# A graph kernel whose one-hot rows of the edge sources are made in one convolution and loaded by four

## The edit

The first convolution (`r0`) makes the one-hot rows as before, now in four buffers of two groups each, and ScalarE issues a store of each group (128 x 3584 bf16, 917,504 bytes) to a DRAM tensor behind the widening of that group; VectorE waits for a store before it writes the buffer again. The other four convolutions make none: ScalarE issues loads of the groups, three to four groups ahead, into four buffers of one group, and the widening waits for the load. Their `rb` tiles and the loads of `pick_b` into them are gone, and so are their 784 comparisons each. 224 groups are 205.5 MB, stored once and loaded four times.

```diff
@@ -150,6 +150,7 @@
         flags = dram("edge_flags", (CH, T, 3))
         coefs = dram("type_coefficients", (CH, T, 8))
         typed = dram("source_and_type", (CH, T), I32)
+        hots_d = dram("one_hot_rows_of_sources", (NBC * HG // 2, 128, 2, KT, 512), BF16)
         x_rows = dram("node_rows", (NP, D))
         x_first = dram("rows_where_runs_begin", (E, D))
         aggd = dram("agg_by_source", (8 * A7, D))
@@ -1243,9 +1244,14 @@
         c_kp, c_cr, c_run, c_tp = (Since(sem(n)) for n in ("c_kp", "c_cr", "c_run", "c_tp"))
         h_oh, h_cv, h_g, h_mk, h_sel = (Since(sem(n)) for n in ("h_oh", "h_cv", "h_pg", "h_mk", "h_sel"))
         c_gs = [[Since(x) for x in pair(n)] for n in ("c_typed_rows", "c_rows")]
+        h_ld = [Since(x) for x in l_st]
+        for x in h_ld:
+            x.base = 32 * NB0 // U0
         LOOP = dict(n=NBC, tb=TBC)
         def conv(no, name, edge, both=False):
@@ -1253,6 +1259,7 @@
             L = ExitStack()
             R = 9 if both else 8
+            make = no == 0 and not both
             Y0 = 0 if both else NG
             NSC, NTR = (6, 13) if both else (0, 6)
             index_c = src_c if both else typed
@@ -1264,15 +1271,20 @@
             run = [sb(f"{name}run{k}", [CH, D, TBC], F32, L) for k in TWO]
             turned = [sb(f"{name}turned{k}", [CH, TBC, D], F32, L) for k in TWO]
             kp = [sb(f"{name}kp{k}", [CH, D, TBC], F32, L) for k in TWO]
-            hb = [sb(f"{name}hb{k}", [128, KT, 1024], BF16, L) for k in TWO]
+            hb = [sb(f"{name}hb{k}", [128, 2 if make else 1, KT, 512], BF16, L) for k in range(4)]
             hot_ = [sb(f"{name}hot{k}", [128, KT, 512], F32R, L) for k in TWO]
             ra = [sb(f"{name}ra{k}", [128, 2048], I16, L) for k in TWO]
-            rb2 = [sb(f"{name}rb{k}", [128, 2048], I16, L) for k in TWO]
+            rb2 = [sb(f"{name}rb{k}", [128, 2048], I16, L) for k in TWO] if make else None
+            def kept(q):
+                return True
             LAG = 2 if both else 1
             mx = [dstf[0:A9 * D, 512 * k:512 * k + 512] for k in range(1 + LAG)]
             c_g = c_gs[both]
             sums_c = sums[0:E, :].rearrange("(p t) f -> p t f", p=CH)
+            KEPT = 16 * sum(kept(q) for q in TWO)
             def groups(b, more):
                 return b.count(HG, more)
@@ -1288,6 +1300,8 @@
                     return from_[some(b, NG + 16 * half, 16), :].rearrange("(a t) c -> a (t c)", a=1).to_broadcast([128, 2048])
                 def load_low(b, half):
+                    if not make:
+                        return
                     if due(n := b.on(-1).count(4 * KT, 2 * KT * half + 2 * KT)):
                         SP.wait_ge(*h_oh.at(n))
                         SP.nop(nofuse=True)
@@ -1404,12 +1418,34 @@
                 loop(PE, body, **LOOP, first=first)
             def conv_scalar():
+                def stored_rows(b, q):
+                    rows = hots_d[bass.ds(b.i * HG + (b.k * (HG // 2) + q // 2), 1), :, q % 2, :, :]
+                    return rows.rearrange("a p c e -> (a p) c e")
+                def keep_rows(b, q):
+                    if make and kept(q):
+                        S.dma_start(stored_rows(b, q), hb[q // 2][:, q % 2, :, :]).then_inc(h_ld[q // 2].sem, 16)
+                def load_rows(b, q):
+                    if q >= HG:
+                        b, q = b.on(1), q - HG
+                    if make or not kept(q) or not b.exists():
+                        return
+                    if due(n := groups(b, q - 3)):
+                        S.wait_ge(*h_cv.at(n))
+                    S.dma_start(hb[q % 4][:, 0, :, :], stored_rows(b, q)).then_inc(h_ld[q % 4].sem, 16)
                 def widen(b, q):
-                    S.wait_ge(*h_oh.at(b.count(4 * KT, KT * (q // 2) + KT)))
+                    if make or not kept(q):
+                        S.wait_ge(*h_oh.at(b.count(4 * KT, KT * (q // 2) + KT)))
+                    else:
+                        S.wait_ge(*h_ld[q % 4].at(b.count(32, 16 * (q // 4) + 16)))
                     if due(n := groups(b, q - 1)):
                         S.wait_ge(*h_g.at(n))
-                    at = 512 * (q % 2)
-                    S.activation(hot_[q % 2][:, :, :], hb[q // 2 % 2][:, :, at:at + 512], ACT.Copy).then_inc(h_cv.sem, 1)
+                    S.activation(hot_[q % 2][:, :, :], hb[q // 2 if make else q % 4][:, q % 2 if make else 0, :, :], ACT.Copy)\
+                        .then_inc(h_cv.sem, 1)
+                    keep_rows(b, q)
                 def copy_always(b, q):
                     if both:
@@ -1436,6 +1472,8 @@
                                 widen(nx, p + 1)
                         elif nx and nx.on(1).exists():
                             widen(nx.on(1), 0)
+                        if nx:
+                            load_rows(nx, p + 4)
                         if p < 3 and b:
                             copy_always(b, HG - 3 + p)
                         if p == 1 and b and b.on(-1).exists():
@@ -1446,6 +1484,8 @@
                             copy_always(nx, p - 3)
                 def first(b):
+                    for q in range(4):
+                        load_rows(b, q)
                     widen(b, 0)
                     steps(b, None)
@@ -1453,20 +1493,27 @@
                     steps(b.on(1) if b.on(1).exists() else None, b)
                 loop(S, body, **LOOP, first=first, last=turn)
+                if make:
+                    for k in range(4):
+                        S.wait_ge(*h_ld[k].at(KEPT * NBC))
             def conv_vector():
                 def one_hot(b, j, c):
                     if j > 3:
                         b, j = b.on(1), j - 4
-                    if not b.exists():
+                    if not make or not b.exists():
                         return
+                    at = 1024 * (j % 2)
                     if c == 0:
                         if j % 2 == 0:
                             V.wait_ge(*h_rb[j // 2].at(b.count(16, 16)))
-                        if due(n := groups(b, 2 * j - 2)):
+                        if due(n := groups(b, 2 * j - 6)):
                             V.wait_ge(*h_cv.at(n))
-                    V.tensor_scalar(hb[j % 2][:, c, :], rb2[j // 2][:, 1024 * (j % 2):1024 * (j % 2) + 1024], pick[:, c:c + 1], None,
-                                    ALU.is_equal).then_inc(h_oh.sem, 1)
+                        if due(n := b.count(KEPT, 0)):
+                            V.wait_ge(*h_ld[j].at(n))
+                    to, of = hb[j][:, :, c, :], rb2[j // 2][:, at:at + 1024].rearrange("p (g e) -> p g e", g=2)
+                    V.tensor_scalar(to, of, pick[:, c:c + 1], None, ALU.is_equal).then_inc(h_oh.sem, 1)
                 def one_hots(nx, p, n):
@@ -1648,12 +1695,14 @@
             conv_vector()
             for of in c_ix + c_co + c_st:
                 of.base += 16 * NBC // 2
-            for of in h_ra + h_rb:
+            for of in h_ra + make * h_rb:
                 of.base += 16 * NBC
+            for of in h_ld:
+                of.base += 32 * NBC
             for of in c_g:
                 of.base += 16 * NG * NBC // 2
             for of, per in ((c_sc, NSC), (c_pr, HG), (c_al, HG * both), (c_tr, NTR), (c_msg, 2), (c_kp, 1), (c_cr, 1), (c_run, 1),
-                            (c_tp, 1), (h_oh, 4 * KT), (h_cv, HG), (h_g, HG), (h_mk, HG), (h_sel, HG)):
+                            (c_tp, 1), (h_oh, 4 * KT * make), (h_cv, HG), (h_g, HG), (h_mk, HG), (h_sel, HG)):
                 of.base += per * NBC
             nc.all_engine_barrier()
```

## What the kernel has to compute

```python
# second network, twice (8 relations, chosen by edge_type)
x_src = x[src]
for r in range(NUM_RELATIONS):
    msg = msg + jnp.where((edge_type == r)[:, None], x_src @ W[r], 0)
agg = jax.ops.segment_sum(msg * norm[:, None], dst, num_segments=num_nodes)
...
# fourth network, three times (8 edge features and a bias)
W = (edge_attr @ ew + eb).reshape(edge_attr.shape[0], 16, 16)
msg = jnp.einsum('ei,eio->eo', x[src], W)
agg = jax.ops.segment_sum(msg, dst, num_segments=x.shape[0])
```

## Baseline

| what | before |
|---|---|
| time, median of 3 | 12305.33 us (12304.47 to 12306.59) |
| the profiled execution | 12300.82 us, span 12299.6 us |
| PE busy | 9706.4 us (79%) |
| VectorE (DVE) busy | 10562.7 us (86%) |
| ScalarE (ACT) busy | 8283.7 us (67%) |
| GpSimd (POOL) busy | 7947.9 us (65%) |
| hardware DMA queues (q1) | 1101.95 MB in 24.3% of the 16 engines' span |
| GpSimd's DMA queue (q0) | 242.28 MB in 9.9% |
| DMA in all | 1345.84 MB, 109 GB/s over the span |

### Profiler output for the unedited kernel

One profiled execution on the slowest core, in us unless ns is written; L12 is line 12 of the kernel. 1 busy time (PEld: TensorE's weight loads), 2 busy tenths in 40 slices (PEclk: granted clock), 3 DMA queues, 4 the chain that ended last, 5 costly groups with the idle time before them and its releaser, 6 DMA issues. The chain is left out here.

```text
span 12299.6 us, 163032 instructions
## 1 busy us (share of the span) xinstructions
PE 9706.4 (79%) x41851; PEld 6736.1 (55%) x41851; DVE 10562.7 (86%) x18258; ACT 8283.7 (67%) x16345; POOL 7947.9 (65%) x6242
## 2 busy tenths in 40 slices
PE   3888888888886079968995688887899589958995
PEld 1333333333332067756774577776677477747774
DVE  5999999999998978757875799996899689968996
ACT  2777777777776057746774588884677467746774
POOL 5555555555554268877886766662688668867886
PEclk6666666666666589989997899997999799979997
DMA  2444444444444232212221111110444244424442
GB/s 74 175 178 176 180 176 175 179 177 180 175 176 159 78 96 78 77 50 83 77 77 43 53 45 44 44 44 16 121 119 119 71 122 119 121 69 124 119 121 67
DMA packets 621652, 1345.84 MB, mean 109 GB/s; under 512 B 258391, under 2 KB 406638, under 8 KB 545102
## 3 DMA queue, kind: packets, MB, share of 16 engines
q1 hardware_dynamic: 420894, 1101.95, 24.3%
q0 software_dynamic: 200624, 242.28, 9.9%
HBM read 617.23 MB, written 726.45 MB: 109 GB/s over the span
## 5 line engine op out<-in xcount | busy, mean ns | idle before, releaser
L570 POOL DMA_INDIRECT h<-in_x,idx x1568 | 2081.0, 1327 | 1622.8 <-DMA efT<-in_edge_attr_t 869.4
L651 ACT ACTIVATE PX<-PX,h 128x16 f32<-128x16 f32 x12544 | 2509.6, 293 | 6.4
L600 PE MATMUL PS<-M,minus_ident 128*128 128x512 f32 x1568 | 1422.0, 1033 | 320.5 <-DVE M L685 320.5
L1853 PE MATMUL PS<-mhr,lhs 128*128 128x392 f32 x6272 | 1262.3, 357 | 229.7 <-DVE lhs L2022 229.0
L1820 POOL DMA_INDIRECT myg<-node_table,mix x784 | 1096.9, 1399 | 481.9 <-issue 244.1
L1381 PE MATMUL PS<-every_weight,dstf 112*128 112x144 f32 (+1 forms) x8960 | 1263.4, 284 | 158.2 <-DVE dstf L1482 157.8
L1381 PEld LDWEIGHTS PS<-every_weight,dstf 112*128 112x128 f32 x8960 | 1227.8, 192 | 289.4 <-DVE dstf L1482 182.7
L1918 ACT ACTIVATE mhr<-mhb 128x1568 fp32r<-128x1568 bf16 x784 | 1141.7, 1505 | 291.8 <-DVE mhb L2011 279.7
L1853 PEld LDWEIGHTS PS<-mhr,lhs 128*128 128x128 f32 x6272 | 1149.2, 193 | 318.5 <-ACT mhr L1918 256.4
L588 PE MATMUL PS<-waug,efT 17*128 17x256 f32 x6272 | 1041.7, 534 | 267.2 <-DVE e L663 245.5
L588 PEld LDWEIGHTS PS<-waug,efT 17*128 17x128 f32 x6272 | 612.0, 251 | 1002.2 <-issue 467.5
(11 more groups left out here) (422 smaller groups left out, 21859.4 us busy)
## 6 DMA issues: line engine op xcount, KB each, us to landing
softmax_maxima<-M SPq DMA_DIRECT2D x196, 1024.0 KB, 3.9
softmax_denominators<-ST SPq DMA_DIRECT2D x196, 1024.0 KB, 3.9
softmax_numerators<-ST SPq DMA_DIRECT2D x196, 1024.0 KB, 6.1
r0rb<-pick_b SPq DMA_DIRECT2D x56, 512.0 KB
r0ra<-pick_a SPq DMA_DIRECT2D x56, 512.0 KB, 3.7
r1rb<-pick_b SPq DMA_DIRECT2D x56, 512.0 KB
r1ra<-pick_a SPq DMA_DIRECT2D x56, 512.0 KB, 3.7
c0rb<-pick_b SPq DMA_DIRECT2D x56, 512.0 KB
```

Source lines behind the costliest of these rows:

```text
L570: PO.indirect_dma_start(h[b.k][:, at(q), :], None, io["x"], bass.IndirectOffsetOnAxis(ap=idx[b.k][:, q:q + 1], axis=0))\
L600: mm = PE.matmul(PS[0:CH, 4 + n, :], minus[:, :], M[b.k % 2][:, n::4, :], start=False, stop=True)
L651: act = S.activation(PX[b.k][:, 1, t, D * i:D * i + D], PX[b.k][:, 0, t, D * i:D * i + D], ACT.Copy, scale=h[b.k][:, t, i:i + 1])
L1853: mm = PE.matmul(PS[:, 6 + k, 0:A7 // 2], lhs[(G * b.k + q) % 2][:, 2 * two + r, part, :], hr[(2 * G * b.k + j) % 4][:, r, k * A7 // 2:(k ...
```

## Timing with the edit

Faster: a run takes 2.6% less time than it did.

The changed kernel takes 11990.74 us, median of 4 runs (11986.72 to 11994.64), beside 12305.96 us for the kernel before, measured with it: ratio 0.9743, 95% interval 0.9726 to 0.976, or 315 us less (309 us between the two profiled executions). The forecast was 12085 us, in a range of 11950 to 12330 us.

A forecast was written before the change was run, and what follows sets the result against it. GpSimd's gathers were full before; once shortened, TensorE would bound the kernel. Savings of 185 us in c plus 59 in r1, less about 25 for r0's stores, made 219 us: 12085 us, 8 in 10 between 11950 and 12330.

The forecast's parts named there:

- GpSimd has no free time, so the removed work pays only if the gathers get shorter: In c0, GpSimd's 24 gathers a block, with issue, make 38.2 of 38.7 us; removing comparisons pays only with shorter gathers.
- A gather waits for VectorE, comparisons included: Gathers take 0.95 us beside little VectorE work, 2.07 us starting into comparisons and a fold; read as GpSimd waiting for VectorE.
- The gather estimate of 1.1 us: With the comparisons gone, a gather was put at 1.1 us, which makes 34 us a block.
- TensorE becomes the limit, 35.3 us a block in c: With shorter gathers, TensorE's busy time sets the block: 988/28 = 35.3 us in c, 974/28 = 34.8 us in r1.
- 1.2 us a block for loads and traffic, and 25 us for the stores: New costs: 1.2 us a block for ScalarE's eight loads and their traffic; about 25 us for stores in r0.
- The estimate of the share: DMA share of a convolution with the loads, less the dropped broadcasts: 0.84, full but not over.
- 38.7 us a block before, 35.3 as TensorE's floor: A c block takes 38.7 us before the change; TensorE's busy time of 988 us over 28 blocks gives 35.3 us.
- 36.2 us a block in r1: Forecast block time in r1 after the change, from 38.3 us before; 28 blocks at 2.1 us less give 59 us.
- the comparisons of r1: The 784 comparisons removed from each of four convolutions were put at some 380 us of VectorE in each.
- The strongest way to the other side, folds back to back that hold gathers longer: Rival in c: consecutive folds and big loads make gathers 1.45 us, blocks 42 us, time about 12550 us; slower 0.14.

## Review

### Why the prediction was right in its direction and in what shortens the gathers, and too small in its gain

**The main cause.** The convolutions (r0 and r1 of the second network, c0 to c2 of the fourth; r0 makes and stores the one-hot rows, the other four load them) ran at the pace of GpSimd's gathers. In c0 672 gathers of 1279 ns and 0.3 us of issue each filled the 1065 us from the first to the last, with 2 us of waiting for another engine; after the change 672 of 1163 ns fill 986.5 us. Summed over the four convolutions the gathers became shorter by 86.0 + 77.9 + 78.5 + 74.5 = 316.9 us (848.8 to 762.8 in r1, 859.8 to 781.9, 857.3 to 778.8 and 858.0 to 783.5 in c0 to c2), and the kernel by 315 us (309 between the profiled executions). They became shorter because VectorE's comparisons in SBUF had held them up: with those put back on spare tiles, with no one waiting for them, the kernel took 12330 us; with as much VectorE time in the same places, in operations on fewer columns read from PSUM, it took 12038 us.

**"GpSimd has no free time, so the removed work pays only if the gathers get shorter": held for r1, and for c as the first limit.** Half of the gathers taken out of the kernel before, with VectorE's work unchanged, brought 358 us: about 100 each in r0 and r1, and 51 to 54 in each c. But VectorE was a close second in c: in that run it was busy 1013 of c0's 1030 us. So in c the relief of VectorE was needed too. With short gathers and VectorE as busy as before (spare operations that read PSUM), c1 took 1167 us from its first gather to that of c2, after the change 1149, before it 1225: some 58 of the 76 us came by the gathers alone, and the rest needed VectorE's free time. In c2, counted to the kernel's end, it was 61 of 76 us. In c0 it was only 23 of 77 us (1206 us, between 1151 after and 1229 before), and why c0 did worse in that run was not found.

**"A gather waits for VectorE, comparisons included": held.** It was read from a gather of 2.07 us that began just ahead of a comparison, with a fold and more comparisons behind. The Trainium skill, "SBUF — State Buffer", section "SBUF: two separate sides", says that a DMA issued from GpSimd has its descriptors written by GpSimd, and that those writes are locked out of a port pair shared with VectorE while VectorE runs a two-port mode. The traces agree: 1.28 us a gather with spare comparisons in SBUF, 1.07 to 1.10 us with spare operations of the same length from PSUM. In which mode the comparisons ran is not in the trace. The gather estimate of 1.1 us was near (1.135 us in r1, 1.16 in c).

**"TensorE becomes the limit, 35.3 us a block in c": fell.** GpSimd still waits for VectorE only 0.6 us in a convolution after the change, and half of the gathers taken out of the changed kernel brought another 265 us, 98 of them in r0 and 39 to 44 in each of the other four. TensorE is a close second there (busy 955 of c0's 988 us). That the block came out at 35.2 us, beside the floor of 35.3, was chance: the gathers set it. The floor was no floor either: TensorE's busy time in c0 fell from 988 to 958 us for the same matmuls. Its granted clock in the stretch of the gathers rose from 0.97 to 0.99 of 2.4 GHz, with TensorE busy 93% of the stretch before and 97% after, and the big matmul's mean went from 410 to 401 ns.

**"1.2 us a block for loads and traffic, and 25 us for the stores": the term that was mis-sized most, and the cause of the miss.** The forecast charged 4 x 28 x 1.2 = 134 us plus 25. Measured: r0, with the stores, takes 1186.6 us from its first gather to that of r1, and took 1187.2. With a seventh of the loaded bytes the kernel took 11971 us instead of 11991, and by the ratios to the kernel before 11 us less, within the noise: the traffic costs some 10 to 20 us at most. It stands in the gathers of c0 to c2 (11, 6 and 9 us longer with all the bytes; r1's 4 us shorter). The issue of the loads was not taken out by itself; but with the comparisons put back and all loads and stores in place the kernel took only 32 us more than before the change. The estimate of the share was near (0.84 forecast, 0.87 measured in c), the price put on it was not: the loads are issued three to four groups ahead, and past the first load of a stage ScalarE waited for none. With this term near 20 instead of 159 us the sum of the forecast would have been some 360 us.

**"38.7 us a block before, 35.3 as TensorE's floor": a smaller error the other way.** The 38.7 us are the whole stage of 1084 us over 28, with its start and its end, which the change does not shorten; the floor was TensorE's busy time alone. From the first to the end of the last gather a block went from 38.0 to 35.2 us in c0 and from 37.6 to 34.5 in r1, which is 2.8 and 3.1 us less and not 3.4 and 3.5, and 84 x 2.8 + 28 x 3.1 = 322 us in all. This offset part of the charge for the loads, so the forecast came nearer than its terms were. Two slips are small: 34.8 + 1.2 is 36.0 and not 36.2 us a block in r1 (6 us in the sum), and the comparisons of r1 were 353 us of VectorE and not 380.

**The strongest way to the other side, folds back to back that hold gathers longer: did not come, but may have a true core.** After the change c0 has gathers of 2.7 us beside three products in a row, which like the folds have both inputs in SBUF:

```profile
8999.59 2.72 POOL L1373 DMA_INDIRECT c0yg<-node_table,c0ix  x1 [0.30 <-issue]
8999.60 1.89 DVE L1550 TENSOR_TENSOR c0yg<-c0yg,c0co 128x512 f32<-128x512 f32 x3
```

Before the change the longest gather of c0 took 2.63 us. In the gaps that VectorE now has, gathers take 0.94 us, and on the mean c's gathers went from 1.28 to 1.16 us. They took 1.08 to 1.10 us where operations that read PSUM stood between the folds, so the folds in a row may cost something; that was not isolated.

### What to carry to other kernels

When two engines look full, remove work from one of them without the other's (here half of the gathers, with VectorE's work as it was): whether the time falls shows if that engine was the limit, and what is then busy all the time is the second. A busy GpSimd that only issues indirect DMAs is not a fixed cost: compare the fastest gather with the mean one, here 0.94 and 1.28 us, and look in the timeline for what VectorE does beside the long ones. Traffic that is issued some groups ahead may be priced by who waits for it, and not by the share of DMA time that it fills.

### What the runs showed of the hardware that I had not expected

- More VectorE work can go with shorter gathers. With 28 PSUM operations a block added to the changed kernel, r1's gathers fell from 1135 to 1072 ns (1057 with longer ones), c0's from 1163 to 1084 ns, and c1's and c2's from 1159 and 1166 to 1103 and 1104 ns. In the timelines a gather that starts in a fold ends 0.8 us after the fold, with a PSUM operation running behind it or not; why there are fewer of these meetings when VectorE is busier was not tried.
- A comparison and the fold behind it hold a gather together. In the kernel before, a gather that began at 6030.77 us, ahead of a comparison of 0.48 and a fold of 0.68 us, took 2.07 us, over 1.1 us more than the shortest, and ended 0.91 us after the end of the fold. With an operation that reads PSUM in the comparison's place a gather that began with it took 0.94 us, though the same fold followed. Read together, and not isolated by a run: the comparison keeps the gather until the fold runs, and the fold keeps it on. Alone, a fold in which a gather starts costs 0.38 us. The comparisons behind the fold add at most 0.1 us. The Trainium skill, "SBUF — State Buffer", section "Who interferes with whom", says that a VectorE instruction with at most one SBUF input outside the two-port modes does not contend with GpSimd: the 0.94 us gathers beside PSUM operations agree. It also says that two SBUF inputs contend with a GpSimd instruction that reads SBUF, and not with one that only writes it; the folds would fit if a gather counts as a reader (1.32 us for one that starts in a fold, 0.94 us for the shortest), which no run here separates.
- A tensor-scalar operation out of PSUM took 0.62 us for 400 columns and 0.48 us for 264, where the comparison of 1024 int16 columns in SBUF took 0.48 us.
- 303 GB/s at a DMA share of 0.89, instead of 132 GB/s at 0.46, made c0's 672 gathers 11 us longer in 988 us.
